# Four graph layers on one core: zeroing eight accumulation tables from a wide zero tile, and summing them through three buffers and two queues

**Profiler page.** How to read it: one execution, slowest core, us unless ns; L and a number is a source line. 1 busy time by engine, 2 the same in 40 slices (tenths; PEclk the granted TensorE clock), 3 DMA queues, 4 the chain that set the end, 5 groups by cost and what they waited for, 6 DMA issues and landing times. The chain is left out here.

```text
span 18116.2 us, 165579 instructions
## 1 busy us (share of the span) xinstructions
PE 9179.6 (51%) x54683; PEld 8278.5 (46%) x54683; DVE 4623.3 (26%) x6452; ACT 1179.5 (7%) x2737; POOL 12590.6 (69%) x11666
## 2 busy tenths in 40 slices
PE   1733333333353333333334333348888887277777
PEld 1733333333333333333333333348888887266666
DVE  1511112111111111211112111145545454233333
ACT  0000001000010000100001000000000000011112
POOL 0177775777757777677774777758888888077776
PEclk9955555555555555555555555555555555588888
DMA  4011111111111111111111111135555555244443
GB/s 77 12 26 26 26 26 26 26 26 26 26 32 26 26 26 26 36 26 26 26 26 31 26 26 26 26 73 118 117 119 119 117 119 102 93 119 119 119 118 97
DMA packets 1010283, 1030.95 MB, mean 57 GB/s; under 512 B 662177, under 2 KB 735035, under 8 KB 1009025
## 3 DMA queue, kind: packets, MB, share of 16 engines
q0 software_dynamic: 559360, 436.96, 15.5%
q1 hardware_dynamic: 450849, 593.13, 10.7%
HBM read 913.49 MB, written 118.30 MB: 57 GB/s over the span
## 5 line engine op out<-in xcount | busy, mean ns | idle before, releaser
L402 POOL DMA_INDIRECT more<-table,idx_slot x8320 | 8080.4, 971 | 3098.6 <-issue 2533.6
L428 PE MATMUL ps<-work,more 128*64 128x128 f32 (+1 forms) x16640 | 3802.5, 422 | 6925.6 <-DMA more<-table,idx_slot 6925.6
L428 PEld LDWEIGHTS ps<-work,more 128*64 128x64 f32 (+1 forms) x16640 | 3396.8, 227 | 7330.4 <-DMA more<-table,idx_slot 7330.4
L961 POOL DMA_INDIRECT scattered<-work,x x1664 | 2789.1, 1676 | 557.5 <-issue 492.2
L447 DVE TENSOR_TENSOR acc<-acc,ps 64x128 f32 (+1 forms) x1040 | 291.8, 281 | 9074.1 <-PE ps L428 9074.1
L1311 POOL DMA_INDIRECT x<-u_table,idx_slot x1664 | 1683.1, 1012 | 683.8 <-issue 499.1
L1017 PEld LDWEIGHTS ps<-rel_parts,acc 125*128 125x128 bf16 x19968 | 1669.5, 173 | 594.8 <-issue 324.0
L1017 PE MATMUL ps<-rel_parts,acc 125*128 125x64 bf16 x19968 | 1536.7, 248 | 560.2 <-DVE acc L1079 340.6
L454 DVE TENSOR_TENSOR work<-row_f,rel 128x1024 f32<-128x1024 f32 x1248 | 1516.2, 1215 | 111.7 <-issue 72.9
L1019 PE MATMUL ps<-x 128*128 128x64 f32 x3328 | 1157.6, 451 | 0.0
L1365 PEld LDWEIGHTS ps<-x 128*128 128x128 f32 x3328 | 862.4, 332 | 227.0 <-issue 194.2
(11 more groups left out here) (156 smaller groups left out, 5310.8 us busy)
## 6 DMA issues: line engine op xcount, KB each, us to landing
more<-table,idx_slot POOLq DMA_INDIRECT x8320, 2.5
x<-dst_pad SPq DMA_DIRECT2D x208, 512.0 KB
x<-src_pad SPq DMA_DIRECT2D x208, 512.0 KB
more<-type_pad SPq DMA_DIRECT2D x208, 512.0 KB
x<-in_dst SPq DMA_DIRECT2D x207, 512.0 KB
scattered<-work,x POOLq DMA_INDIRECT x1664
x<-u_table,idx_slot POOLq DMA_INDIRECT x1664
x<-in_edge_attr SPq DMA_DIRECT2D x207, 128.0 KB
```

Source lines behind the costliest of these rows:

```text
L402: nc.gpsimd.indirect_dma_start(rows[:, s, u, 0:64], None, table, bass.IndirectOffsetOnAxis(k.idx_slot[:, s, u:u + 1], 0)).then_inc(gathere ...
L428: ins = nc.tensor.matmul(ps[0:width, s, 0:P], rows[:, s, u, 0:width], oh[:, s % 2, u, :], start=u == 0, stop=u == U - 1)
L961: nc.gpsimd.indirect_dma_start(k.scattered[u][:, :], bass.IndirectOffsetOnAxis(k.s_idx[:, s, u:u + 1], 0), k.s_out[:, s, u, :], None, comp ...
```

**Starting point.**

| what | us |
|---|---|
| measured time, median of 3 runs | 18,136.8 (18,127.0 to 18,163.44) |
| span of the profiled execution | 18,116.2 |
| SyncE issuing the zeros of the tables, in `load_and_index` | 81.7 to 375.1 |
| `count_src`, first VectorE instruction to the first of norm0 | 375.7 to 762.7 |
| norm0, until the first copy of the gather phase | 762.7 to 822.6 |
| `scatter_to_src`, its last indirect DMA issued at | 15,415.2 |
| `add_scattered`, first load issued to the first instruction of the next norm | 15,424.1 to 15,639.4 |

**Computes.**

```python
    h = jnp.maximum(_layernorm(x, axis=-1), 0.0)
    x = x + _L0_gnn_ref(h, ...)          # degree count over src, weighted sum by dst
    h = jnp.maximum(_layernorm(x, axis=-1), 0.0)
    x = x + _L1_gnn_ref(h, ...)          # four graph convolutions, each a sum by dst
    h = jnp.maximum(_layernorm(x, axis=-1), 0.0)
    x = x + _L2_gnn_ref(edge_index, edge_type_500, h, L2_gnn_rel_embed, edge_weight)
    h = jnp.maximum(_layernorm(x, axis=-1), 0.0)
    x = x + _L3_gnn_ref(h, ...)          # an MLP per edge, summed by dst, an MLP per node

    # _L2_gnn_ref:
        src = edge_index[1]
        dst = edge_index[0] % num_nodes
        msg = (ent_embed[src] + rel_embed[edge_type]) * edge_norm[:, None]
        out = jax.ops.segment_sum(msg, dst, num_segments=num_nodes)
```

**Change tried.**

`load_and_index` clears `t` with a fourth memset on VectorE and writes the 12,500 rows of each table from it; the 129 rows behind them still come from the 64-wide zero tile. The wait for all late loads moves from the norm ahead of the scatter to `count_src`, on SyncE. `add_scattered` alternates its loads between the queues of SyncE and ScalarE, uses `t`, `acc` and `x1` as buffers, and has a semaphore for each buffer; a load waits only until its buffer has been added.

```diff
--- before.py
+++ after.py
@@ -126,7 +126,7 @@
         late += [(pad[0:k.e].rearrange("(p n) -> p n", p=4), of.rearrange("(p n) -> p n", p=4))
                  for pad, of in zip(k.edge_pad, (a.src, a.dst, a.edge_type_500))]
         for table in k.scattered:
-            late += [(table[0:k.n, :].rearrange("(p b) f -> p b f", b=k.nb), k.zeros[0:k.m, :].unsqueeze(1).to_broadcast([k.m, k.nb, 64])),
+            late += [(table[0:k.n, :].rearrange("(p b) f -> p b f", b=k.nb), k.t[:, :, :]),
                      (table[k.n:k.n + P, :], k.zeros[:, :]), (table[k.n + P:k.n + P + 1, :], k.zeros[0:1, :])]
         k.late_loads = len(late)
         row = lambda v, n: v.rearrange("(a n) -> a n", a=1).to_broadcast([n, v.shape[0]])
@@ -151,7 +151,7 @@
             for to, of in rest:
                 sp.dma_start(to, of).then_inc(rest_loaded, 16)
             sp.wait_ge(pads_ready, 1)
-            sp.wait_ge(zeroed, 3)
+            sp.wait_ge(zeroed, 4)
             fill = k.groups * GE - k.e
             fills = k.fill[0:1, 0:fill], k.fill[0:1, 0:fill], k.acc[0:1, 0:fill].bitcast(I32)
             stored = len(fills) + 1
@@ -188,6 +188,7 @@
             nc.vector.memset(k.fill[0:1, :], PADDED).then_inc(pads_ready, 1)
             nc.vector.memset(k.we[:, :], 0.0).then_inc(zeroed, 1)
             nc.vector.memset(k.zeros[:, :], 0.0).then_inc(zeroed, 1)
+            nc.vector.memset(k.t[:, :, :], 0.0).then_inc(zeroed, 1)
             nc.vector.memset(k.acc[0:1, 0:GE], 0.0).then_inc(zeroed, 1)
             dve.wait_ge(iota_made, 2)
             then(nc.vector.tensor_copy(k.row_f[:, :], k.row_i[:, :]))
@@ -279,13 +280,17 @@
             count(k.groups - 2, 0)
             count(k.groups - 1, 1, last=True)
 
+        @block.sync
+        def _(sp):
+            sp.wait_ge(k.late_loaded, 16 * k.late_loads)
+
         @block.scalar
         def _(act):
             act.wait_ge(step, 1)
             nc.scalar.activation(k.inv_s[:, :], k.inv_s[:, :], ACT.Sqrt).then_inc(rooted, 1)
 
 
-def norm_relu(nc, k, name, scale=None, add_to_x=False, inv_from=None, clear_acc=False, ones=False, store=True, late=False):
+def norm_relu(nc, k, name, scale=None, add_to_x=False, inv_from=None, clear_acc=False, ones=False, store=True):
 
 
 
@@ -370,8 +375,6 @@
 
         @block.sync
         def _(sp):
-            if late:
-                sp.wait_ge(k.late_loaded, 16 * k.late_loads)
             if inv_from is not None:
                 sp.wait_ge(inv_copied, 1)
                 sp.dma_start(k.inv_row.rearrange("(b p) -> b p", p=M), k.inv_turned).then_inc(inv_stored, 16)
@@ -1132,23 +1135,31 @@
 
 def add_scattered(nc, k):
 
-    loaded, added = phase_sems(nc, k, "tables_loaded", "tables_added")
-    halves = k.t[:, :, :], k.acc[0:k.m, 0:k.nb * 64].rearrange("p (b f) -> p b f", b=k.nb)
+    added, = phase_sems(nc, k, "tables_added")
+    loaded = phase_sems(nc, k, *(f"tables_loaded_{b}" for b in range(3)))
+    buffers = [k.t[:, :, :]] + [v[0:k.m, 0:k.nb * 64].rearrange("p (b f) -> p b f", b=k.nb) for v in (k.acc, k.x1)]
+
+    def load(eng, j):
+        if j >= 3:
+            eng.wait_ge(added, j - 2)
+        eng.dma_start(buffers[j % 3], k.scattered[j][0:k.n, :].rearrange("(p b) f -> p b f", b=k.nb)).then_inc(loaded[j % 3], 16)
+
     with nc.Block() as block:
         @block.sync
         def _(sp):
-            for j in range(SCATTERS):
-                if j >= 2:
-                    sp.wait_ge(added, j - 1)
-                if j:
-                    sp.wait_ge(loaded, 16 * j)
-                sp.dma_start(halves[j % 2], k.scattered[j][0:k.n, :].rearrange("(p b) f -> p b f", b=k.nb)).then_inc(loaded, 16)
+            for j in range(0, SCATTERS, 2):
+                load(sp, j)
+
+        @block.scalar
+        def _(act):
+            for j in range(1, SCATTERS, 2):
+                load(act, j)
 
         @block.vector
         def _(dve):
             for j in range(SCATTERS):
-                dve.wait_ge(loaded, 16 * (j + 1))
-                nc.vector.tensor_tensor(k.x[:, :, :], k.x[:, :, :], halves[j % 2], ALU.add).then_inc(added, 1)
+                dve.wait_ge(loaded[j % 3], 16 * (j // 3 + 1))
+                nc.vector.tensor_tensor(k.x[:, :, :], k.x[:, :, :], buffers[j % 3], ALU.add).then_inc(added, 1)
                 dve.wait_ge(added, j + 1)
 
 
@@ -1714,7 +1725,7 @@
         convolve_wide(nc, k, "third", k.w3, k.b3, k.w4, residual=True)
         sum_by_dst(nc, k, k.table[0:n, :], 64)
         add_fourth(nc, k)
-        norm_relu(nc, k, "norm2", clear_acc=True, late=True)
+        norm_relu(nc, k, "norm2", clear_acc=True)
         scatter_to_src(nc, k)
         add_scattered(nc, k)
         norm_relu(nc, k, "norm3", clear_acc=True, store=False)
```

**Forecast.** In both changed places, the start and the sum of the tables, everything else was taken to wait for DMA. 18,137 - 127 (start) - 15 (sum) = 17,995 us; predicted 17,990 us, range 17,840 to 18,030.

**Outcome.** Change in run time: -0.92%.

The changed kernel takes 17,973.9 us (median of 4 runs, 17,958.19 to 17,992.16), against 18,142.98 us for the kernel before (now 4 runs): a ratio of 0.9908 with a 95% interval of 0.9894 to 0.9922, or 169 us less. The forecast was 17,990 us.

What follows compares the result with a forecast made beforehand.

Steps and rivals of the forecast that it cites:

- A queue takes only so much ahead: Zeroing issue on SyncE: a queue has room for some 64 pieces per engine, so SyncE is held until six of eight tables are written.
- The size of the start: Zeroing in the first phase: issuing ends near 248 us (82 + 22 + 144) instead of 375, gaining 127 us.
- The moved wait and the new memset cost nothing: Last writes land near 300 us inside the 385 us degree count, costing nothing; the memset, about 6 us, hides behind edge loads.
- The sum: Adding the tables: overlap closes gaps between loads but bytes stay, 13 to 20 us gained; near 100 if queue two brings other engines.
- The strongest way to slower: Table zeroing: long writes crawl at about 30 GB/s, the wait outlasts the count by some 200 us: 18,330 us; slower 0.02.

**Why the prediction was right, and where a term was off.**

**The main cause.** The time fell by 169 us because SyncE is let go of the first phase 140 us earlier. Before the change it issued zeros for eight tables in pieces of 256 bytes until 375.1 us, while every other engine waited at the end of the phase; after it, in runs of 25.6 KB, until 235.2 us. Of the 140 us, 94 come from the faster writes (136 instead of 91 GB/s), and 46 are writing that is left to run beside the count. With the zeroing of the change and the old sum the kernel was 148 us faster than before on its chip; with the wide tile kept but the pieces cut back to 256 bytes the count started at 374.0 us again, and the writes moved at the old 91 GB/s. So it is the length of the runs. The sum of the tables gives another 16 us. These 156 us are 14 more than the prediction's sum of 127 and 15 us. The remaining 13 us of the measured 169 show in no stretch that the change touches and lie inside its interval (141 to 192 us).

**A queue takes only so much ahead: held.** The prediction read this from two small weight loads that took 7.53 us to issue behind the load of `x`, and put the room at some 64 pieces per engine, two tables of 33 pieces each on five engines. In the trace after, SyncE went on with 349 packets still to start (6.29 MB, the last two tables, 46 us at 136 GB/s). The kernel before went on with 529 left, but at 256 bytes they are 0.13 MB, so there the issue ended with the last write. With each transfer issued as 112 and 13 runs 913 were left, 8.79 MB. That is about 70, 106 and 57 per engine, if five, five and sixteen engines hold them (a share of 0.32 of sixteen is five): the room goes by pieces and not by bytes, and 64 is its size rather than an exact limit. A count in transfers would not do, since both kernels issue 24 for the tables. With the issue moved behind the meeting of the engines the count started at 82.4 us and the kernel was 323 us faster than before on its chip (17,783.54 us against 18,106.35), by the ratios 154 us more than the change gave: the hold, not the writing, was left on the path.

**The size of the start: off by 13 us.** The prediction set 127 us, as 22 us for the copies of the edge lists in front of the tables and six times 24 us; measured were 140 us. The order held, and so did the 24 us: SyncE needed 24.3 us for each of the last six tables. The term that was off is the first, for which the prediction showed no row. The copies moved at 269 GB/s between 82 and 90 us, and the first 25.6 KB packet of a table started at 92.1 us, so they took some 10 us; the kernel before moved 266 GB/s in the same 8 us. With 10 us the same sum gives 236 us for the end of the issue. It ended at 235 us, not 248, and the writes at 282, not 300.

**The moved wait and the new memset cost nothing: held.** The count took 387.0 us before and after, and 387 us too when all table writes ran beside it; the memset of `t` took 5.39 us in a stretch where VectorE waits for the edges anyway (its next work on them began at 34.67 us, before the change at 34.64).

**The sum: held, and for the reason given.** The forecast was 13 to 20 us, because loads issued ahead remove the gap between two loads while the bytes stay; the stretch went from 215.4 to 199.2 us. Two loads in flight move no more than one (share 0.31, 134 GB/s). With all loads on SyncE's queue and three buffers the sum took 199.8 us, so the gain is the closed gap between loads (23.7 us a table instead of 26) and the second queue gives nothing. The Trainium skill, page DMA: Bandwidth & Descriptors, section "Issuing engines are not separate DMA queues", says that issuing from several engines only saves the time of issuing; the trace agrees, 199.2 against 199.8 us.

**Why one 125-run transfer fills so little.** With each transfer issued as 112 and 13 runs the share rose from 0.32 to 1.0 and the sum fell to 136 us, so the number of runs confines a transfer to few engines. The Trainium skill, page DMA: Bandwidth & Descriptors, section "Why a DMA increments its semaphore by 16 and not by 1", takes as the number of engines the largest one up to 16 that divides the slowest dimension of both sides: 5 of 16 for 125, which is 0.3125. The trace agrees, with a share of 0.31 to 0.32 for pieces of 25.6 KB. The share alone does not count engines, as it adds up the times of packets and these can overlap: it was 0.40 for the writes in pieces of 256 bytes, at 91 GB/s, and 1.87 at 70 to 79 us of the changed kernel.

**The strongest way to slower** was that the long writes outlast the count. They ended at 282 us, 340 us before the norm that needs `t`. Its price of 200 us also left out the hold: by the prediction's own count the issue would wait for six tables, and at the 30 GB/s it assumed these take 640 us, which puts the norm some 370 us later than before.

**What to carry to other kernels.**

A long list of DMA issues at the end of a phase holds the issuing engine as soon as the queue's room is full, and with it every engine that meets there: look at the duration of the issue lines, that of the issue behind a large transfer above all (0.27 us for a table of 12,500 pieces, 35 us for the few rows behind it), and move issues that nothing needs yet behind the meeting. Pieces, not bytes, fill the room, so longer runs both move faster (136 instead of 91 GB/s) and leave more of the work behind (6.29 instead of 0.13 MB). Before adding a queue, look at the DMA share of one transfer: if it is 5/16 with long runs, the remedy is the number of runs (112 + 13 instead of 125), not a second issuer.

**What the runs showed of the hardware that was not expected.**

Sixteen engines did not give 16/5 of the rate of five. With each table transfer issued as 112 and 13 runs the share was 1.0, but the rate was 291 GB/s for the writes and 221 GB/s for the loads in the windows read, against 136 and 134 at a share of 0.32; per sixteenth of the engines that is 18 and 14 GB/s instead of 27 (rate divided by engines, with five for the share of 0.32). A share of 1.0, the times of packets added up, does not say that all sixteen moved bytes all the time. What holds them back was not tried and stays open.
